# The mLSTM stages of a four-layer network on one core: broadcast maxima and biased exponentials in place of logits on TensorE

**Profile.** One profiled execution on the slowest core, in us unless ns is written; L12 is line 12 of the kernel. 1 busy time (PEld: TensorE's weight loads), 2 busy tenths in 40 slices (PEclk: granted clock), 3 DMA queues, 4 the chain that ended last, 5 costly groups with the idle time before them and its releaser, 6 DMA issues. The chain is left out here.

```text
span 2263.0 us, 28307 instructions
## 1 busy us (share of the span) xinstructions
PE 1590.3 (70%) x10148; PEld 1164.7 (51%) x10148; DVE 881.4 (39%) x2337; ACT 615.3 (27%) x1238; POOL 480.4 (21%) x624
## 2 busy tenths in 40 slices
PE   3587772565577599999993677774998367448783
PEld 2253431232344455699993444444998145347773
DVE  3667665886355431111114445434000355350002
ACT  1243331222333111111111344441333132112221
POOL 2322200000144400011111321102222124323331
PEclk7787876666688699999997798885999577659997
DMA  6553401000200330088873643304896300037776
GB/s 153 109 90 67 90 7 56 1 1 17 68 2 1 110 133 8 3 308 311 320 265 108 128 80 67 60 2 162 312 346 236 122 1 1 15 98 251 234 257 202
DMA packets 110942, 271.56 MB, mean 120 GB/s; under 512 B 14370, under 2 KB 68132, under 8 KB 95652
## 3 DMA queue, kind: packets, MB, share of 16 engines
q1 hardware_dynamic: 102740, 247.73, 35.5%
q0 software_dynamic: 8064, 22.03, 3.1%
HBM read 235.24 MB, written 34.47 MB: 119 GB/s over the span
## 5 line engine op out<-in xcount | busy, mean ns | idle before, releaser
L2109 PE MATMUL f_ps_a<-f_xT,f_wup 128*128 128x128 f32 x2064 | 260.3, 283 | 0.9 <-ACT f_xT L2179 0.9
L2109 PEld LDWEIGHTS f_ps_a<-f_xT,f_wup 128*128 128x128 f32 x2064 | 251.5, 200 | 2.4 <-ACT f_xT L2179 1.7
L2122 PE MATMUL f_ps_y<-f_wdown,f_hT 128*128 128x256 f32 x1032 | 239.9, 383 | 3.3 <-issue 3.3
L2122 PEld LDWEIGHTS f_ps_y<-f_wdown,f_hT 128*128 128x128 f32 x1032 | 192.1, 193 | 26.9 <-issue 3.7
L2010 POOL DMA_INDIRECT y_rows<-f_y,f_row x84 | 82.9, 987 | 477.2 <-ACT f_y L2205 239.9
L435 PE MATMUL a_ps_t<-a_q_stack,a_k_stack 99*128 99x256 bf16 x512 | 117.0, 321 | 89.8 <-DMA a_q_stack<-m_parts 53.0
L435 PEld LDWEIGHTS a_ps_t<-a_q_stack,a_k_stack 99*128 99x128 bf16 x512 | 41.1, 105 | 163.2 <-DVE a_masked_s L598 50.8
L588 DVE TENSOR_REDUCE a_maxima<-a_ps_n 128x2 f32<-128x512 f32 x128 | 82.3, 687 | 105.5 <-PE a_ps_n L424 104.3
L424 PE MATMUL a_ps_n<-a_k_stack,a_q_stack 96*128 96x256 bf16 x512 | 104.7, 301 | 26.6 <-DVE a_maxima L584 14.8
L531 ACT ACTIVATE a_probs<-a_masked_s 128x512 f32<-128x512 f32 x128 | 79.8, 629 | 150.4 <-DVE a_masked_s L598 149.9
L584 DVE CUSTOM_DVE_ANT_0 a_junk<-a_ps_n,a_mask 128x256 f32<-128x256 f32 x256 | 94.5, 419 | 57.9 <-PE a_ps_n L424 57.9
(11 more groups left out here) (318 smaller groups left out, 2907.2 us busy)
## 6 DMA issues: line engine op xcount, KB each, us to landing
f_wup<-in_f_experts SPq DMA_DIRECT2D x44, 1024.0 KB, 8.2
f_wdown<-in_f_experts SPq DMA_DIRECT2D x23, 1028.0 KB, 6.7
f_wdown<-in_f_experts SPq DMA_DIRECT2D x23, 1024.0 KB, 5.1
f_wup<-in_f_experts SPq DMA_DIRECT2D x46, 512.0 KB, 9.0
f_wup<-in_f_experts SPq DMA_DIRECT2D x78, 256.0 KB, 4.5
f_wdown<-in_f_experts SPq DMA_DIRECT2D x39, 512.0 KB, 4.8
a_q_stack<-q_parts SPq DMA_DIRECT2D x96, 128.0 KB, 6.9
k_parts<-a_k_parts SPq DMA_DIRECT2D x16, 384.0 KB, 2.6
```

Of the source, the lines that this page charges most:

```text
L2109: last = pe.matmul(bank[:, q % 2, f * P:(f + 1) * P], wup[:, i % sets, half, col:col + P], xT[:, i % 2, k, :], start=(k == 0), stop=(k == ...
L2122: last = pe.matmul(ps_y[:, v % 2, 0:D], hT[:, i % 2, f * P:(f + 1) * P], wdown[:, i % sets, f * D:(f + 1) * D], start=(f == 0), stop=(f == ...
```

**Timings so far.**

- time, median of 3 (lowest to highest): 2264.82 us (2260.43 to 2265.84)
- the profiled execution: its time, its span: 2264.83 us, 2263.0 us
- mean granted TensorE clock: 0.807
- busy share PE, PEld, DVE, ACT, POOL: 70%, 51%, 39%, 27%, 21%
- first and last `decay` exponential starts: 592.1 us, 1930.2 us

**Computes.**

```python
log_f = jax.nn.log_sigmoid(fg)            # ig, fg: gates, linear in [q, k, v]
cs = jnp.cumsum(log_f, axis=-1)
log_D = jnp.where(tril, cs[..., :, None] - cs[..., None, :], -jnp.inf) + ig[..., None, :]
max_log_D = jnp.max(log_D, axis=-1, keepdims=True)
D = jnp.exp(log_D - max_log_D)
C = jnp.einsum('bhsd,bhtd->bhst', q, k) / jnp.sqrt(dh) * D
normalizer = jnp.maximum(jnp.abs(C.sum(-1, keepdims=True)), jnp.exp(-max_log_D))
h = jnp.einsum('bhst,bhtd->bhsd', C / (normalizer + EPS), v)
hn = (h - h.mean(-1, keepdims=True)) / jnp.sqrt(h.var(-1, keepdims=True) + 1e-5)
```

**Patch.** The maxima go to DRAM as rows and come back broadcast over all partitions into `lb` (three sets, one batch each). GpSimd writes 1e30 where the key lies after the query. ScalarE computes exp(a - m) with m from `lb` and a, turned so that keys lie on partitions, as bias; the matmuls into ps_m, the splits and the selectors are gone. Gates of four batches are computed at once, 32 rows apart, ahead of all heads, with all eight norms. Scores are computed two heads at a time. The mean of each head's output is removed by a matmul with `away` (identity less a block of 1/dh) in the same step as the turning; the variance and the scaled output read that PSUM bank. The order of the work is written out instead of coming from the table. x is no longer loaded in this stage (it was not in either use).

```diff
-            def logits(n):
-                decay_ready.wait(pe, n, 0)
-                pe.matmul(ps_m[:, 0:S], selb[:, r, 0:P], m_parts[:, par, :], ...)
-                ...
-            def decays(n):
-                m_ready.wait(act, n, 1)
-                act.activation(decay[:, n % (2 * QUAD)], ps_m[:, 0:W], ACT.Exp).then_inc(decay_ready.sem, 1)
+            def store_maxima(half):
+                sp.wait_ge(mx_ready, half + 1)
+                for j in range(HALF_BATCHES):
+                    sp.dma_start(m_rows[HALF_BATCHES * half + j, 0, 0:nh], mx[ROW_STEP * j:ROW_STEP * j + nh, half]
+                                 ).then_inc(m_stored, 16)
+                sp.wait_ge(m_stored, 16 * HALF_BATCHES * (half + 1))
+            def load_maxima(b):
+                if b >= LB_SETS:
+                    sp.wait_ge(decay_ready, (b - LB_SETS + 1) * nh)
+                to = lb[:, b % LB_SETS]
+                sp.dma_start(to[:, :, 0:S], m_rows[b, :, 0:nh].broadcast_to([P, nh, S])).then_inc(lb_in[b % LB_SETS], 16)
+                sp.dma_start(to[:, :, S:W], m_rows[b, :, 0:nh, P:S].broadcast_to([P, nh, P])).then_inc(lb_in[b % LB_SETS], 16)
+            def mask(b):
+                pool.wait_ge(lb_in[b % LB_SETS], 32 * (b // LB_SETS + 1))
+                for at in (0, S):
+                    diagonal = lb[:, b % LB_SETS, :, at:at + P]
+                    pool.affine_select(diagonal, diagonal, [[0, nh], [1, P]], ALU.is_ge, FUTURE, base=0,
+                                       channel_multiplier=-1).then_inc(masked, 1)
+            def decays(n):
+                act.wait_ge(masked, 2 * b + 2)
+                ...
+                act.activation(decay[:, n % (2 * QUAD), 0:S], lb[:, b % LB_SETS, h, 0:S], ACT.Exp, scale=-1.0,
+                               bias=aT[:, half, 0, row:row + 1])
+                act.activation(decay[:, n % (2 * QUAD), S:W], lb[:, b % LB_SETS, h, S:W], ACT.Exp, scale=-1.0,
+                               bias=aT[:, half, 1, row:row + 1]).then_inc(decay_ready, 1)
+            def scores(u):
+                wait_for(pe, c_ready, 2 * u - 2)
+                for n in (2 * u, 2 * u + 1):
+                ...
+            def turn_out(b):
+                ...
+                        last = pe.matmul(ps_w[:, 1, at:at + P], o_raw[:, g, t * P:(t + 1) * P], away[:],
+                                         start=True, stop=True)
+            turn(0)
+            turn(1)
+            gates_of_context(0)
+            turn(2)
+            turn(3)
+            gates_of_rest(0)
+            for b in range(HALF_BATCHES, B):
+                turn(b)
+            gates_of_context(1)
+            gates_of_rest(1)
+            scores(0)
+            scores(1)
+            turn_a(0)
+            turn_a(1)
+            for u in range(units + 4):
+                if 1 <= u and u + 1 < units:
+                    scores(u + 1)
+                ...
+                if u % 2 == 0 and 1 <= u // 2 <= nquads:
+                    weigh(u // 2 - 1)
+                b = ended(u, 1)
+                if b is not None:
+                    turn_out(b)
```

More of the change, by code:

```diff
@@ L999, with mlstm_phase @@
 LOWEST = -3.0e38
-PART_ROWS = 32
-PAIRS = B // 2
+FUTURE = 1e30
 QUAD = 4
[L1005 to L1039, removed]
+ROW_STEP = 32
+HALF_BATCHES = B // 2
+LB_SETS = 3
+AHEAD_PAIRS = 3
+def mlstm_phase(nc, name, x_dst, ctx_dram, ctxT_dram, consts, w, m_rows, gate_col, nh, plus_one):
     dh = D // nh
@@ L1043, in mlstm_phase @@
     W = S + P
-    R = 2 * nh
     G = TB * nh
-    heads = range(B * nh)
+    nheads = B * nh
+    nquads = nheads // QUAD
+    units = nheads // 2
+    per_batch = nh // 2
+    scale_after = 4 if nh == 8 else 3
     qk_scale = 1.0 / float(np.sqrt(dh))
@@ L1049, in mlstm_phase @@
         m = Space(nc, ctx, name)
-        wg = m.sb("wg", [P, 6, 2, 64])
-        ib = m.sb("ib", [R, 1])
-        fb = m.sb("fb", [R, 1])
+        wg = m.sb("wg", [P, 6, 2, ROW_STEP])
+        ib = m.sb("ib", [P, 1])
+        fb = m.sb("fb", [P, 1])
         ow = m.sb("ow", [P, D])
         owg = m.sb("owg", [P, D])
[L1055 to L1058, removed]
@@ L1084, in mlstm_phase @@
[L1084 to L1089, removed]
+        stats = m.sb("stats", [P, 2, TB, 6])
+        mv = m.sb("mv", [P, 2, TB, 2])
+        veps = m.sb("veps", [P, 2, TB])
+        rstd = m.sb("rstd", [P, 2, TB])
+        xn = m.sb("xn", [P, 2, TB, D])
+        xnT = m.sb("xnT", [P, B, KC, S])
@@ L1090, in mlstm_phase @@
+        zabs = m.sb("zabs", [P, 2, S])
+        zmin = m.sb("zmin", [P, 2, S])
+        ex = m.sb("ex", [P, 2, S])
+        lg = m.sb("lg", [P, 2, S])
+        logf = m.sb("logf", [P, 2, S])
+        cs = m.sb("cs", [P, 2, S])
+        a = m.sb("a", [P, 2, S])
+        mx = m.sb("mx", [P, 2, S])
+        mlog = m.sb("mlog", [P, 2, S])
+        e = m.sb("e", [P, 2, S])
+        aT = m.sb("aT", [P, 2, TB, P])
+        eT = m.sb("eT", [P, 2, TB, P])
+        lb = m.sb("lb", [P, LB_SETS, nh, W])
         decay = m.sb("decay", [P, 2 * QUAD, W])
@@ L1176, in mlstm_phase @@
-        sum_ready = Tally(m.sem("sum_ready"), 1)
+        stats_done = m.sem("stats_done")
+        mv_ready = m.sem("mv_ready")
+        eps_added = m.sem("eps_added")
+        rstd_ready = m.sem("rstd_ready")
+        xn_ready = m.sem("xn_ready")
+        xn_turned = m.sem("xn_turned")
+        xnT_copied = m.sem("xnT_copied")
+        gates_ready = m.sem("gates_ready")
+        zabs_ready = m.sem("zabs_ready")
+        zmin_ready = m.sem("zmin_ready")
+        ex_ready = m.sem("ex_ready")
+        lg_ready = m.sem("lg_ready")
@@ new lines, in mlstm_phase @@
+        logf_ready = m.sem("logf_ready")
+        cs_ready = m.sem("cs_ready")
+        a_ready = m.sem("a_ready")
+        mx_ready = m.sem("mx_ready")
+        mlog_ready = m.sem("mlog_ready")
+        e_ready = m.sem("e_ready")
+        a_turned = m.sem("a_turned")
+        aT_ready = m.sem("aT_ready")
+        e_turned = m.sem("e_turned")
+        eT_ready = m.sem("eT_ready")
+        m_stored = m.sem("m_stored")
+        lb_in = [m.sem(f"lb_in{i}") for i in range(LB_SETS)]
+        masked = m.sem("masked")
@@ new lines, in mlstm_phase @@
+        decay_ready = m.sem("decay_ready")
+        scores_ready = m.sem("scores_ready")
+        c_ready = m.sem("c_ready")
+        quad_done = m.sem("quad_done")
+        o_unloaded = m.sem("o_unloaded")
+        o_turned = m.sem("o_turned")
+        total_turned = m.sem("total_turned")
+        total_ready = m.sem("total_ready")
+        den_step = m.sem("den_step")
+        den_ready = m.sem("den_ready")
+        den_taken = m.sem("den_taken")
+        sq_ready = m.sem("sq_ready")
+        vsum_ready = m.sem("vsum_ready")
@@ L1177, in mlstm_phase @@
+        var_step = m.sem("var_step")
+        grstd_ready = m.sem("grstd_ready")
+        scaled = m.sem("scaled")
+        weighted = m.sem("weighted")
+        sum_ready = m.sem("sum_ready")
+        stored = m.sem("stored")
         ident = consts["ident"]
@@ L1182, in row_of, with ended, wait_for, load_context @@
         def row_of(b, h):
[L1183 to L1203, removed]
+            return ROW_STEP * (b % HALF_BATCHES) + h
+        def ended(u, after):
+            b, odd = divmod(u - after, per_batch)
+            return b - 1 if odd == 0 and 1 <= b <= B else None
+        def wait_for(engine, sem, count):
+            if count > 0:
+                engine.wait_ge(sem, count)
         @block.sync
         def _(sp):
-            def load(b):
-                if x_src is not None:
-                    sp.dma_start(xin[:, b], rows(x_src, b)).then_inc(x_in[b], 16)
+            def load_context(b):
                 sp.dma_start(cT[:, b], ctxT_dram[b].rearrange("(k p) s -> p k s", p=P)).then_inc(c_in[b], 16)
@@ L1219, in _ @@
             sp.dma_start(fb[:], w["fb"]).then_inc(gates_in, 16)
-            sp.dma_start(sel[:], w["sel"]).then_inc(weights_in, 16)
-            sp.dma_start(lower[:], w["lower"]).then_inc(weights_in, 16)
+            for b in range(B):
+                load_context(b)
+            sp.dma_start(away[:], w["away"]).then_inc(weights_in, 16)
             sp.dma_start(ow[:], w["ow"].broadcast_to([P, D])).then_inc(weights_in, 16)
-            load(2)
-            load(3)
-            load_values(0)
@@ L1226, in _ @@
-            load_values(1)
+            for b in range(2):
+                load_values(b)
+            store_maxima(0)
+            for b in range(LB_SETS):
+                load_maxima(b)
             for b in range(2, B):
-                if b >= 4:
-                    load(b)
                 load_values(b)
+            store_maxima(1)
+            for b in range(LB_SETS, B):
+                load_maxima(b)
             if x_dst is not None:
                 for b in range(B):
-                    sum_ready.wait(sp, b, 1)
-                    sp.dma_start(rows(x_dst, b), xin[:, b]).then_inc(stored.sem, 16)
-                stored.wait(sp, B - 1, 16)
+                    sp.wait_ge(sum_ready, b + 1)
```

(265 more changed lines are left out.)

503 lines of the change are left out of this document (80 added, 423 removed).

**Effect.** Run time went down by 6.1%.

| | before | after |
|---|---|---|
| time, median of 4 | 2262.62 us | 2123.51 us (2121.94 to 2131.28) |
| ratio (95% interval) | | 0.9391 (0.9364 to 0.9418) |
| profiled execution: time, span | 2264.83, 2263.0 us | 2124.38, 2122.5 us |

A forecast was written before the change was run, and what follows sets the result against it. The logits-bank chain was taken to bound both stages: 45 + 95 + 12 = 152 us for 202, 45 + 70 + 12 = 127 us for 180, about 100 us less, minus 10 us for clock: 2175 us, between 2135 and 2215.

The forecast's parts named there:

- a chain, the one bank of logits: Both mLSTM stages: TensorE refills the bank only after ScalarE's exponential; ScalarE idled 94.2 us for it in the first stage.
- the opening: Start of each mLSTM stage: becomes serial, with 45 us estimated to the first decay, where the stage took 25 us.
- the work left in them: First loop: scores and weighing 65 to 75 us on TensorE, ScalarE's exponentials 45 us, GpSimd about 90 us.
- GpSimd as the new limit: First loop: power, residual steps, masks and small steps on GpSimd come to about 90 us.
- The masks: First loop: 16 GpSimd masks of 1,024 elements, at the residual's rate or half that time, 20 to 40 us.
- ScalarE's two exponentials: First loop: two shorter exponentials per head on ScalarE, estimated at 45 us from the 490 ns of the long one.
- Pairs do overlap less: First loop on TensorE: scores in pairs overlap less than in quads, so 65 to 75 us with the turns.
- a lower clock: Granted clock, 0.69 to 0.78 before, expected to fall; 10 us taken off the gain of about 100 us.
- The two stages: The mLSTM stages before the change, taken as 202 and 180 us long, forecast to become 152 and 127 us.
- the tail: End of each mLSTM stage, after its loop: stays near 12 us.
- rounding 103 to 100: The gain over both mLSTM stages, given in the prediction as about 100 us.
- masks of 7.6 us: Slower case: masks at three times the residual's rate, GpSimd some 180 us in the first loop, time about 2290 us; chance 0.03 slower.

**Why the prediction was right in direction and too small.**

The main cause of the 139 us: the preparation of later batches (norms, turns, gates, sums, maxima, splits) no longer stands between the heads; the logits are the smaller part. With the preparation of batches 2 to 7 left out of the kernel before, its two loops fell from 301.9 to 211.0 us and the kernel took 2182.8 us (ratio 0.9633); with the logits alone left out, to 259.0 us and 2231.6 us (0.9839); with both, to 168.2 us and 2142.2 us (0.9451). So preparation is worth 90.9 us alone and 90.8 us on top of the logits. The change reached 145.4 us and paid 20.5 us more in the two openings, to which it moved the preparation. That gives preparation 91 - 20.5, about 70 us, the logits about 43 us, and leaves 23 us, most of it in the second loop (83.2 to 64.0), for the new finish of a batch and the rest of the rebuilding; that part was not run alone.

Three things stay open. No run parts the place of the preparation from its amount: the runs left it out, the change moved it. Left out, it freed 27.2 and 30.0 us of VectorE and 23.3 and 28.7 us of TensorE in the two loops, and the loops lost 41.0 and 49.9 us, more than either engine's work. That each engine also waits in its own order for the others would account for it; it is seen in single places (9 us between two heads while the gates of a later pair pass through TensorE, ScalarE and VectorE), not summed over the loops. No run holds the clock either: the granted clock of the loops, 0.82 and 0.71 before, rose to 0.87 and 0.83 without preparation and came to 0.73 in both without logits, so the shares contain what the clock gave and took. And the shares hold for the kernel before: with six logits matmuls a head and an exchange put back into the kernel after, it took 2215.8 us, 92 us more, and its first loop 163.3 us.

Point by point:

- The prediction took the loops to be bound by a chain, the one bank of logits that TensorE and ScalarE hand to and fro, and named the preparation only as a cost of the opening. This step failed: in the kernel before, the logits were worth 43 us of the loops, the preparation 91. The chain was read from ScalarE's 94.2 us of waiting for logits. But a wait is put down to the instruction that ended it, and TensorE was often late with the logits because other work stood ahead of them in its order. In this stretch of the kernel before, scores (m_ps_q) and weighing (m_ps_o) hold TensorE, at a granted clock of 0.50, while ScalarE waits 5.16 us:

```profile
665.17 1.24 PE L1386 MATMUL m_ps_q<-m_xnT,m_cT 32*128 32x256 f32 x8 [0.60 <-DVE m_c L1651]
...
666.76 1.08 PE L1427 MATMUL m_ps_o<-m_c,m_va 128*32 128x256 f32 x8
...
670.56 0.49 ACT L1508 ACTIVATE m_decay<-m_ps_m 128x384 f32<-128x384 f32 x1 [5.16 <-PE m_ps_m L1409]
```

  Nor does the wait measure the cost. With the preparation left out, ScalarE still waited 73.9 us for logits in a first loop that had lost 41.0 us; leaving the logits out as well took 32.2 us more from this loop:

```profile
ACT m_decay L1508 <- PE m_ps_m L1409: 73.9, 57, 4.8
```

  The exchange by itself takes 1.2 us a head in a stretch at a granted clock of 1.00 where nothing else intervenes; that would be 77 us for 64 heads (an estimate), in a loop of 158 us:

```profile
677.86 0.28 PE L1400 MATMUL m_ps_m<-m_m_parts,m_selb 96*128 96x256 bf16 x1 [0.58 <-ACT m_decay L1508]
...
679.06 0.28 PE L1400 MATMUL m_ps_m<-m_m_parts,m_selb 96*128 96x256 bf16 x1 [0.58 <-ACT m_decay L1508]
```

- That the direction came right all the same is in part luck: the loops after were added up from the work left in them, and preparation was not in that list, so its removal was in the sum though not among the reasons.
- The loops were put at 95 and 70 us with GpSimd as the new limit; they took 81.4 and 64.0 us. The masks were over-sized, 20 to 40 us forecast and 17.1 us measured, and GpSimd is busy 56.6 of 81.4 us, with 10.3 and 11.6 us ahead of the loop and behind it. ScalarE's two exponentials were under-sized (45 us forecast, 56.8 measured), but ScalarE is not the limit either (55.6 of 81.4 us). Pairs do overlap less, as forecast (29.2 us of scores, 16.1 us in quads), yet the new kernel with scores in quads takes 2117.9 us, so pairs were no part of the gain.
- The opening was put at 45 us and took 36.0 and 33.6 us. In it a running sum for four batches in 128 rows takes hardly longer than one for two in 16 (692 and 678 ns); what else made the opening shorter than forecast was not followed up.
- Of the gain 10 us were taken off for a lower clock. The granted clock in the loops was 0.82 and 0.71 before and is 0.82 and 0.82: nothing was given back.
- The two stages were put at 202 and 180 us before the change. By the same marks on both sides they take 206.3 and 193.3 us, because the windows of the prediction, chosen by eye, left out some of the beginning and the end; the tail that it put at 12 us is 18.8 and 24.3 us to the next part.

The sum of the miss, 51 us: 18 from the stages cut short, 21 from the parts after (279 forecast, 258.1 measured: loops and openings 20 too long each, tails 19 too short), 10 from the clock, and 3 from rounding 103 to 100. The side that would have made it slower, masks of 7.6 us, did not come near: a mask took 1.09 us.

A remainder in the new kernel: in its first loop no exponential starts between 620.4 and 628.5 us. The load of batch 3's maxima stands behind the second store in the order of SP and is issued at 613.2 us, about 5 us after its buffer came free. GpSimd waits 10.0 us for it before the mask, and the finish of batch 0 queues behind that mask; VectorE waits 8.1 us for that finish, with the next `combine` behind it; and ScalarE waits 6.1 us for `combine` to free a `decay` buffer. The waits of this loop (who waited for whom, us, times, longest):

```profile
POOL m_lb L1210 <- DMA m_lb<-m_rows: 14.2, 3, 10.0
DVE m_hs L1539 <- POOL m_grstd L1229: 18.4, 6, 8.1
ACT m_decay L1428 <- DVE m_c L1513: 6.6, 3, 6.1
```

**What to carry to other kernels.**

When an engine waits long for one releaser, ask what the releaser was doing before it: here the logits often came late because of other work in TensorE's order, and leaving them out freed 43 us in two loops, where the first alone showed 94 us of waits for them. Work for later batches put between the steps of a tight loop is not free on engines that look idle; leaving it out took 91 us from the two loops, and doing all of it ahead lengthened the openings by 20 us. When a change moves work, count what the place that it leaves gains, not only what the new place pays. Measure two stages by the same events before and after, not by windows chosen by eye.

**What the runs showed of the hardware.**

- VectorE's time for a running sum hardly depended on the number of rows here. Over 256 elements it takes 678 ns in 16 rows and 692 ns in 128:

```profile
L1590 DVE TENSOR_TENSOR_SCAN m_cs<-m_ones,m_logf 16x256 f32<-16x256 f32 x4 | 2.7, 678 | 0.1
```

```profile
L1490 DVE TENSOR_TENSOR_SCAN m_cs<-m_ones,m_logf 128x256 f32<-128x256 f32 x2 | 1.4, 692 | 0.1
```

- Splitting one ScalarE exponential of 384 elements from PSUM (490 ns) into 256 and 128 elements from SBUF cost 498 + 389 = 887 ns. Half of the elements took 389 ns where all took 498, so that by these two some 280 ns go with the instruction (an estimate). The Trainium skill, "VectorE: DVE Perf Modes", section on the TRN2 errata, says that SBUF-source operations of VectorE and ScalarE pay a fixed extra cost per instruction. The trace agrees that much of the time is fixed; how much of it comes from reading SBUF, no run here shows.
- Taking five of six logits matmuls away lowered the granted clock of the loop from 0.82 to 0.66 and lengthened the scores matmuls from 521 to 655 ns, so that the time stayed (ratio 0.9984). Less work on TensorE was not less time here.
- A GpSimd mask over 1,024 elements takes 1.09 us, less than one of its multiplications of two inputs over 512 (1.26 us).
